# Two layer norms: the centred tokens are copied to SBUF, squared on GpSimd and scaled in place

### What does this kernel compute?

```python
def _layernorm(x, g, b):
    mu = jnp.mean(x, axis=-1, keepdims=True)
    var = jnp.mean(jnp.square(x - mu), axis=-1, keepdims=True)
    return (x - mu) * jax.lax.rsqrt(var + EPS) * g + b
...
xt = x.reshape(B, C, H * W).transpose(0, 2, 1)
xn = _layernorm(xt, norm1_g, norm1_b)
...  # shifted 7x7 windows, attention, projection
x = x + xr
xt = x.reshape(B, C, H * W).transpose(0, 2, 1)
xn = _layernorm(xt, norm2_g, norm2_b)
h = jax.nn.gelu(xn @ fc1_w + fc1_b, approximate=False)
h = h @ fc2_w + fc2_b
return x + h.transpose(0, 2, 1).reshape(B, C, H, W)
```

### Which lines change?

In both layer norms VectorE now has two operations in a step: it copies the centred tokens from PSUM to `xn_h1` (for the first layer norm in window order), and later multiplies them there in place with the inverse deviation. The square moves from ScalarE to GpSimd, which reads the copy in `xn_h1`. ScalarE keeps Ln and Exp. The loops are written out; TensorE centres three steps ahead where it was two; the scratch moves to the end of `x2`, in rings of three. GpSimd makes the first two `to_windows` after the squares of steps 10 and 13, and folds the gain into `fc1` after the squares and no longer before.

```diff
-        LN_RING = 4
-        ln_part = Carve(arena, arena_cols)
-        ln_part(xw_end)
-        ln_sq, ln_lv, ln_rs = ([ln_part(STEPC) for _ in range(LN_RING)] for _ in range(3))
+        CENTRES, SQUARES, LOGS = 4, 3, 3
+        ln_part = Carve(x2, QUADS * PADW * PADW)
+        ln_part(QUADS * PADW * PADW - (2 * SQUARES + LOGS) * STEPC)
+        ln_sq, ln_rs = ([ln_part(STEPC) for _ in range(SQUARES)] for _ in range(2))
+        ln_lv = [ln_part(STEPC) for _ in range(LOGS)]
...
 # TensorE
+                def centre(j):
+                    if j in before_centre:
+                        pe.wait_ge(*before_centre[j])
+                    if j >= CENTRES:
+                        pe.wait_ge(s["taken"], j - CENTRES + 1)
+                    nc.tensor.matmul(psum[:, j % CENTRES, 0:STEPC], E("center"), x[:, j * STEPC:(j + 1) * STEPC],
                                      start=True, stop=True).then_inc(s["centred"], 1)
...
+                def variance(j):
+                    if j in before_variance:
+                        pe.wait_ge(*before_variance[j])
                     pe.wait_ge(s["squared"], j + 1)
+                    if j >= 4:
+                        pe.wait_ge(s["logvar"], j - 3)
+                    nc.tensor.matmul(psum[:, CENTRES + j % 4, 0:STEPC], E("mean"), ln_sq[j % SQUARES],
+                                     start=True, stop=True).then_inc(s["var"], 1)
+
+                for j in range(3):
+                    centre(j)
+                for j in range(STEPS):
+                    variance(j)
+                    if j + 3 < STEPS:
+                        centre(j + 3)
...
-            layer_norm(ln_sems[0], second=x_rest_loaded)
+            layer_norm(ln_sems[0], {NW: (x_rest_loaded, 16)}, {})
...
-            layer_norm(ln_sems[1], x1_ready)
+            layer_norm(ln_sems[1], {j: (x1_ready, j + 1) for j in range(STEPS)}, {1: (x1_ready, STEPS)})
...
 # ScalarE
-                def square(j, u):
-                    act.wait_ge(s["centred"], j + 1)
-                    nc.scalar.activation(ln_sq[u], psum[:, u, 0:STEPC], ACT.Square).then_inc(s["squared"], 1)
...
+                log_variance(0)
+                for j in range(STEPS):
+                    if j + 1 < STEPS:
+                        log_variance(j + 1)
+                    inverse_std(j)
...
 # VectorE
-                        nc.vector.tensor_tensor(cols, centred, scale, ALU.mult).then_inc(s["scaled"], 1)
+                def take(j):
+                    dve.wait_ge(s["centred"], j + 1)
+                    cols, centred = xn_h1[:, j * STEPC:(j + 1) * STEPC], psum[:, j % CENTRES, 0:STEPC]
+                    if windows:
+                        cols, centred = window_rows(cols.rearrange("p (w n) -> p w n", w=NW)), window_order(centred)
+                    nc.vector.tensor_copy(cols, centred).then_inc(s["taken"], 1)
+
+                def scale(j):
+                    dve.wait_ge(s["squared"], j + 1)
+                    dve.wait_ge(s["rstd"], j + 1)
+                    cols = xn_h1[:, j * STEPC:(j + 1) * STEPC]
+                    nc.vector.tensor_tensor(cols, cols, ln_rs[j % SQUARES], ALU.mult).then_inc(s["scaled"], 1)
+
+                for j in range(4):
+                    take(j)
+                for j in range(STEPS):
+                    scale(j)
+                    if j + 4 < STEPS:
+                        take(j + 4)
...
 # GpSimd
+            def square(s, j):
+                gp.wait_ge(s["taken"], j + 1)
+                if j >= SQUARES:
+                    gp.wait_ge(s["var"], j - SQUARES + 1)
+                cols = xn_h1[:, j * STEPC:(j + 1) * STEPC]
+                nc.gpsimd.tensor_tensor(ln_sq[j % SQUARES], cols, cols, ALU.mult).then_inc(s["squared"], 1)
+
+            for j in range(STEPS):
+                square(ln_sems[0], j)
+                if j in (10, 13):
+                    s = j // 13
+                    gp.wait_ge(ln_sems[0]["scaled"], s + 1)
+                    to_windows(s, s, first=True)
             gp.wait_ge(late_loaded, 16)
             for t in range(HTILES):
                 nc.gpsimd.tensor_scalar(fc1_g[t], L("fc1", t, HTILES), L("n2g"), None, ALU.mult).then_inc(fc1_folded, 1)
-            for s in range(2):
-                gp.wait_ge(ln_sems[0]["scaled"], s + 1 + LN_RING)
-                to_windows(s, s, first=True)
...
             for s in range(2, STEPS):
                 step(s, s % 2, windows=s + 2 < STEPS)
+            for j in range(STEPS):
+                square(ln_sems[1], j)
```

More of the change, by code:

```diff
@@ L192, in build @@
             "x_loaded early_loaded late_loaded out_stored vb_taken")
-        ln_sems = [{n: sem(f"ln{i}_{n}") for n in "centred squared var logvar rstd scaled".split()} for i in (1, 2)]
+        ln_sems = [{n: sem(f"ln{i}_{n}") for n in "centred taken squared var logvar rstd scaled".split()} for i in (1, 2)]
         vb_mm, xw_ready, v_mm, q_mm, k_mm, qk_ready, v_ready = sems("vb_mm xw_ready v_mm q_mm k_mm qk_ready v_ready")
@@ L311, in _, with layer_norm @@
         def _(pe):
[L312 to L316, removed]
+            def layer_norm(s, before_centre, before_variance):
+                def centre(j):
[4 more added lines that the diff above has]
+                    nc.tensor.matmul(psum[:, j % CENTRES, 0:STEPC], E("center"), x[:, j * STEPC:(j + 1) * STEPC],
@@ L317, in centre @@
                                      start=True, stop=True).then_inc(s["centred"], 1)
-                def variance(j, u):
+                def variance(j):
+                    if j in before_variance:
+                        pe.wait_ge(*before_variance[j])
                     pe.wait_ge(s["squared"], j + 1)
-                    nc.tensor.matmul(psum[:, LN_RING + u, 0:STEPC], E("mean"), ln_sq[u], start=True, stop=True).then_inc(s["var"], 1)
-                if input_ready:
-                    pe.wait_ge(input_ready, STEPS - 2)
@@ L456, in _ @@
                 k_project(s)
-            pe.wait_ge(ln_sems[0]["scaled"], STEPS + LN_RING)
+            pe.wait_ge(ln_sems[0]["scaled"], STEPS)
             scores(0, 0, 0, first=True)
@@ L535, in gather_rest @@
                 mm.then_inc(gather_mm, 1)
-            pe.wait_ge(ln_sems[1]["scaled"], STEPS + LN_RING)
+            pe.wait_ge(ln_sems[1]["scaled"], STEPS)
             fc1(0, 0, first=True)
@@ L693, in layer_norm, with log_variance, inverse_std @@
             def layer_norm(s):
-                def square(j, u):
-                    act.wait_ge(s["centred"], j + 1)
-                    nc.scalar.activation(ln_sq[u], psum[:, u, 0:STEPC], ACT.Square).then_inc(s["squared"], 1)
-                def inverse_std(j, u):
+                def log_variance(j):
                     act.wait_ge(s["var"], j + 1)
-                    nc.scalar.activation(ln_lv[u], psum[:, LN_RING + u, 0:STEPC], ACT.Ln, bias=E("eps")).then_inc(s["logvar"], 1)
+                    if j >= LOGS:
+                        act.wait_ge(s["rstd"], j - LOGS + 1)
+                    nc.scalar.activation(ln_lv[j % LOGS], psum[:, CENTRES + j % 4, 0:STEPC], ACT.Ln, bias=E("eps")).then_inc(s["logvar"], 1)
+                def inverse_std(j):
                     act.wait_ge(s["logvar"], j + 1)
[L703 to L713, removed]
+                    if j >= SQUARES:
+                        act.wait_ge(s["scaled"], j - SQUARES + 1)
+                    nc.scalar.activation(ln_rs[j % SQUARES], ln_lv[j % LOGS], ACT.Exp, scale=-0.5).then_inc(s["rstd"], 1)
+                log_variance(0)
[3 more added lines that the diff above has]
+                    inverse_std(j)
             nc.scalar.preload_act_table_set("natural_log_exp_and_others")
@@ L787, in _ @@
             act.wait_ge(qb_ready, 3)
-            act.wait_ge(ln_sems[0]["scaled"], STEPS + LN_RING)
+            act.wait_ge(ln_sems[0]["scaled"], STEPS)
             for s in range(2):
@@ L921, in _ @@
         def _(dve):
-            for i, s in enumerate(ln_sems):
-                nc.vector.memset(token[:, i:i + 1], 0.0).then_inc(s["scaled"], LN_RING)
             dve.wait_ge(early_loaded, 16)
```

### What did one profiled run look like?

How to read it: one execution, slowest core, us unless ns; L and a number is a source line. 1 busy time by engine, 2 the same in 40 slices (tenths; PEclk the granted TensorE clock), 3 DMA queues, 4 the chain that set the end, 5 groups by cost and what they waited for, 6 DMA issues and landing times.

```text
span 540.1 us, 11364 instructions
## 1 busy us (share of the span) xinstructions
PE 478.4 (89%) x4746; PEld 284.7 (53%) x4746; DVE 313.7 (58%) x476; ACT 277.5 (51%) x475; POOL 140.2 (26%) x135
## 2 busy tenths in 40 slices
PE   4968879888888888888889899999999999999993
PEld 2426646656566656655644455556455755444430
DVE  0327655555666556665533113364499759997981
ACT  2985664556666565656569644531533333442231
POOL 3204443344333444343300000001100322132342
PEclk9999998999999999999999999989999999999998
DMA  8200000000000000000000000000000000001023
GB/s 357 95 0 2 3 2 2 1 2 3 3 3 1 2 2 2 3 2 2 2 1 0 1 1 0 0 1 0 0 2 0 1 0 0 1 0 45 2 56 81
DMA packets 1203, 9.25 MB, mean 17 GB/s; under 512 B 256, under 2 KB 256, under 8 KB 768
## 3 DMA queue, kind: packets, MB, share of 16 engines
q1 hardware_dynamic: 1152, 8.52, 4.6%
HBM read 6.11 MB, written 2.41 MB: 16 GB/s over the span
## 4 chain that ended last, share of the span: by engine, by line
PE 66%; DVE 12%; ACT 10%; issue 8%; DMA 1%; POOL 1%; ACTq 0%; POOLq 0%; DVEq 0%; SPq 0%
PE psum L599 10%; PE psum L378 7%; PE psum L389 6%; PE psum L485 6%; PE psum L493 6%; PE psum L357 4%; DVE arena L1119 4%; ACT arena L701 3%; PE psum L568 3%; DVE arena L961 3%; PE psum L419 3%; PE psum L363 3%; PE psum L404 3%; ACT arena L697 2%; PE psum L415 2%
## 5 line engine op out<-in xcount | busy, mean ns | idle before, releaser
L1189 POOL TENSOR_TENSOR arena<-arena 128x588 f32<-128x588 f32 x64 | 78.6, 1228 | 153.3 <-DVE arena L963 153.3
L1119 DVE SCALAR_TENSOR_TENSOR arena<-xn_h,dwork,arena 128x784 f32<-128x784 f32 x90 | 93.9, 1106 | 0.0
L961 DVE TENSOR_TENSOR arena<-psum,early 128x588 f32<-128x588 f32 x64 | 49.2, 769 | 60.2 <-PE psum L378 59.3
L599 PE MATMUL psum<-xn_h,dwork 128*128 128x392 f32 x216 | 73.1, 494 | 0.0
L742 ACT ACTIVATE arena<-psum 98x588 f32<-98x588 f32 x64 | 42.5, 664 | 46.8 <-PE psum L389 46.8
L735 ACT ACTIVATE arena<-arena 128x588 f32<-128x588 f32 x64 | 44.7, 698 | 39.5 <-POOL arena L1189 39.5
L389 PE MATMUL psum<-early,arena 128*98 128x128 f32 x384 | 55.1, 280 | 1.5 <-ACT arena L742 1.5
L599 PEld LDWEIGHTS psum<-xn_h,dwork 128*128 128x128 f32 x216 | 40.3, 189 | 30.4 <-issue 1.7
L963 DVE TENSOR_REDUCE arena<-arena 128x12 f32<-128x588 f32 x64 | 49.0, 766 | 2.2
L378 PE MATMUL psum<-arena 64*49 64x147 f32 x1024 | 47.1, 299 | 1.4 <-DVE arena L961 1.4
L389 PEld LDWEIGHTS psum<-early,arena 128*98 128x98 f32 x384 | 39.2, 127 | 15.9 <-issue 13.2
(11 more groups left out here) (115 smaller groups left out, 724.0 us busy)
## 6 DMA issues: line engine op xcount, KB each, us to landing
x<-x_in SPq DMA_DIRECT2D x2, 1568.0 KB, 9.3
out<-x SPq DMA_DIRECT2D x16, 147.0 KB
late<-late_in SPq DMA_DIRECT2D x1, 2034.5 KB, 15.3
early<-early_in SPq DMA_DIRECT2D x1, 794.5 KB, 4.4
```

Of the source, the lines that this page charges most:

```text
L599: mm = nc.tensor.matmul(psum[:, 2 + 2 * d + bank, 0:CC], diag[b % 2][j], h1[b][:, c * CR + dy:(c + 1) * CR + dy, dx:dx + W], start=j == 0, ...
L961: nc.vector.tensor_tensor(score[p].rearrange("p (b n) -> p b n", b=2), psum[:, 0:2, 0:UC // 2], rel, ALU.add).then_inc(s_biased, 1)
L1119: nc.vector.scalar_tensor_tensor(acc, src, weight, acc, ALU.mult, ALU.add).then_inc(tap_added, 1)
L1189: nc.gpsimd.tensor_tensor(v, v, top, ALU.subtract).then_inc(s_shifted, 1)
```

### What were the times without the change?

| what | value |
|---|---|
| time, median of 3 runs | 542.61 us (542.34 to 546.71) |
| time of the profiled execution | 542.25 us |
| its span | 540.1 us |
| granted TensorE clock, mean | 0.986 |
| busy: PE / DVE / ACT / POOL | 478.4 / 313.7 / 277.5 / 140.2 us |
| first layer norm, 9 to 36 us: PE / DVE / ACT / POOL busy | 25.26 / 9.06 / 22.75 / 3.92 us |
| second, 272 to 301 us: PE / DVE / ACT / POOL busy | 24.80 / 10.21 / 25.06 / 0.00 us |

### Did it help?

Run time went up by 1.6%.

The changed kernel takes 553.23 us (median of 4 runs, 552.13 to 554.10); the kernel before, run beside it, 543.18 us. The ratio is 1.016, 95% interval 1.012 to 1.021: slower, by 1 to 2%. In a later round it was 552.57 against 542.87 us, ratio 1.013 (1.005 to 1.022). One execution of the kernel before in the experiments, 801.88 us at a mean granted clock of 0.556, is a slow one and stands in no ratio or median here.

The account below looks back on a forecast made before the run. ScalarE was taken to bound the layer norms at 1.43 us a step, with TensorE's 1.32 us left at best. Saving 3.5 us, losing 2 to the longer chain and 2 to spreads gave +0.5 us: 543.1 us, range 540.3 to 548.0.

Parts of the forecast that it names:

- ScalarE set the pace before, 1.43 us a step, and TensorE needs 1.32: Layer norm before the change: ScalarE never waits, 1.43 us a step; TensorE close behind with two 0.66 us stretches, 1.32 us.
- At best TensorE's 1.32 us remains: Layer norm steps: with the square off ScalarE, TensorE's 1.32 us is left, saving 0.11 us in each of 32 steps, 3.5 us.
- The chain of the first step grows by 1 us in each layer norm: First step of each layer norm: the 0.57 us copy and POOL's 0.94 us square instead of 0.48 add 2 us in all.
- A square that meets VectorE's in-place scaling costs POOL 1.34 us instead of 0.94: Squares on POOL: 0.94 us alone plus 0.4 us beside VectorE's scaling, 1.34 us, no better than TensorE.
- Two spreads between the squares cost up to 2 us: First layer norm: two spreads of 1 us each stand between squares, where POOL has no slack, up to 2 us more.
- The rival: Layer norm steps: scaling stretched by 0.5 us makes VectorE's step 1.64 us, kernel 551 us; slower by over 1% given 0.13.

### Why was the prediction wrong?

It forecast 543.1 us (540.3 to 548.0), no change; the kernel takes 553.2 us. The main cause is a ring, a chain that goes round through four engines: VectorE takes its scaling of one step ahead of its copy of four steps later, that copy releases its square on GpSimd, that its variance on TensorE and that its Ln on ScalarE, and ScalarE takes the Exp of the step before only behind that Ln, which releases the scaling three steps behind the first. One turn takes 4.70 us in the second layer norm, 1.57 us a step where ScalarE's pace had been 1.43. Two things together make it too slow: only three steps are under way in a turn, and 0.64 us of it is lost where scalings and squares make each other stand still. With one reordering alone, Exp directly behind its own Ln, so that four steps are under way, the step fell to 1.32 us and the kernel to 545.4 us, where the kernel before took 544.6 us on the same chip (ratio 1.004, 1.001 to 1.008). With the inverse deviations in PSUM alone, three steps still under way but nothing standing still, a step took 1.35 us and the kernel 546.8 us.

- **ScalarE set the pace before, 1.43 us a step, and TensorE needs 1.32.** Right. The second figure is the step that the kernel reached once four steps were under way.
- **"At best TensorE's 1.32 us remains: 0.11 us saved in each of 32 steps, 3.5 us."** This is the step that failed. It compared the rates of single engines, took the slowest for the pace and put the time of a round through several engines at nothing. Between first and last variance of the second layer norm 15 steps took 22.4 us after (284.19 to 306.58) against 21.1 us before (276.46 to 297.57): 1.3 us lost where 1.6 were to be saved. The written order of ScalarE (the Ln of the next step ahead of this step's Exp) and of VectorE (the copy of step j+4 behind the scaling of step j) stood in the diff; laid end to end they give the ring, and the prediction never laid them so. The mutual hold-up that it did see went into POOL's rate alone, not into such a round.
- **The chain of the first step grows by 1 us in each layer norm.** Right: in the second, from the first centring matmul to the first variance 1.40 us passed before (275.06 to 276.46) and 2.39 us after (281.80 to 284.19). From the last variance to the next stage, which the prediction left out, 0.4 us more came on top (2.88 us before, 3.27 after).
- **A square that meets VectorE's in-place scaling costs POOL 1.34 us instead of 0.94.** The addition is right for the case that was described: in the kernel with Exp directly behind its Ln, where squares follow each other without a pause, one takes 1.21 us, 0.37 us more than alone where the prediction added 0.4, and the next starts 1.31 us after it. A square alone takes 0.84 us, not 0.94. By the Trainium skill, GPSIMD Engine Reference, section "Elementwise — side-by-side cycle accounting" (2.6 cycles an element at 1.2 GHz), it would be 0.85 us, an estimate, and the trace agrees (0.84 us). But POOL was not the pace: it was busy for half of the second layer norm, 14.25 of 28.00 us. With three steps under way POOL is idle when a copy comes late; in each turn two of the three scalings then meet a square that started ahead of them, and take 0.91 and 1.17 us for 0.57. This sits in the ring and lengthens it: with the inverse deviations put in PSUM, so that a scaling has one SBUF operand only, scalings took 0.56 us, three steps 4.06 us in place of 4.70, and the kernel 546.8 us.
- **Two spreads between the squares cost up to 2 us.** In kind right: TensorE waited 0.80 and 1.40 us behind them, and the first layer norm lost 3.4 us where the second, which has none, lost 2.7. So they cost 0.7 us at most, not 2.
- **The rival: VectorE and POOL hold each other up, 551 us.** Near in time and half right in kind. The scalings were stretched, by 0.34 and 0.60 us where it said 0.5, but VectorE did not become the pace (17.25 of 22.39 us busy between first and last variance); stretched scalings cost time because the ring was too short to hide them. Either cure alone, a fourth step under way or no shutting out, brought the layer norms from 57.7 us back to 50.8 and 51.9 us (51.6 before); both together to 49.5 us and the kernel to 542.2 us, no faster than before beyond the interval. So even at its best the change had about 2 us to give.

Outside the layer norms the first profile was 6 us longer in stages that nothing had changed. Their matmuls ran at a lower granted clock there, 0.54 over 38 to 48 us for one. When the changed kernel ran again the clock over the same stretch was 1.00 and it still took 552.6 us; the kernel before spread over 7 us of span on one chip with mean clocks of 0.969 to 0.983. Keeping TensorE busy through the idle ends of the layer norms changed the time by less than 1 us. At an equal mean clock of 0.983 the two kernels were about 8 us apart, of which the layer norms hold 7.0. The microseconds outside the layer norms are not shown to come from the change, and their cause stays open.

### What carries over to other kernels?

When work moves to an idle engine, do not only compare busy times by engine: write down each engine's program order, follow one step round through all engines until it comes back to the first, and divide the length of that turn by the number of steps it passes. A software pipeline that takes one operation of the next step ahead of one of this step (Ln of j+1 before Exp of j) can take a step out of the ring, as it did here. Put in the lengths that the operations have beside each other and not alone: here a turn of 4.06 us without the hold-up was as fast as before, one of 4.70 us with it was slower. If every engine has idle time in a stage and the stage is not waiting for data from outside, look for such a ring before blaming the engine that the chain of waits names most.

### What did the runs show of the hardware?

A GpSimd square of SBUF data and a VectorE product of two SBUF operands of 392 columns each do not share: here whichever came second waited. The loss can fall on either side, and it changed sides with a mere reordering on ScalarE: scalings of up to 1.17 us beside squares of mostly 0.84 us in the changed kernel, squares of 1.21 us beside scalings of 0.57 us in its second layer norm with Exp directly behind its Ln. With one operand of the product in PSUM both vanish (0.56 and 0.84 us).
